# Attention with transposed queries and block-diagonal keys, ahead of a routed expert layer

### What is the reference?

```python
q = (query @ Wq.T + bq).reshape(B, T, H, D).transpose(0, 2, 1, 3)
k = (key @ Wk.T + bk).reshape(B, S, H, D).transpose(0, 2, 1, 3)
v = (value @ Wv.T + bv).reshape(B, S, H, D).transpose(0, 2, 1, 3)
scores = jnp.einsum('bhtd,bhsd->bhts', q, k) * scale + attn_mask[None, None, :, :]
scores = jnp.where(pad, -jnp.inf, scores)
scores = scores + spatial_bias + directional_bias      # both are the same tensor here
out = jnp.einsum('bhts,bhsd->bhtd', jax.nn.softmax(scores, axis=-1), v)
...
x = x + tanh(g_xattn[0]) * xattn(layernorm(x), ctx, ctx, ...)    # out @ Wo.T + bo
x = x + tanh(g_ffn[0]) * ffn(layernorm(x), ...)
# ffn: expert_idx = argmax(x @ Wr.T + br); relu(x @ W1.T + b1) @ W2.T + b2 of that expert
```

### What does the change do?

The queries and keys are projected with the weights as the stationary operand, so that they come out transposed and in f32 (`qT`, `k_ps`). VectorE writes the keys, with their bias, into `kblk`, which holds four copies, each masked to one head of every 32 rows; a product of 32 rows and 256 columns then gives the scores of four heads of a batch. The padding mask moves out of the product into a mask for each pair, which GpSimd adds to the bias in place of `halfmask`. The values are projected once for both batches. In the value product the probabilities are the weights, and its output needs no transpose. The first normalisation has its statistics taken four pairs at a time in steps -1 and 1 to 7. GpSimd masks the bias of pair n - 1 before it splits the maxima of pair n - 2. No slots of 25 rows, `arr`, `arrT`, `oU` or bias product of the queries and keys is left.

```diff
-        tokT_ps, qk_ps = b4[:, 0:256], b4[:, 0:256]
-
-        o_ps = b5[:, 0:256]
-        arr_ps = b5[:, :].bitcast(F16).rearrange("p (a g t) -> p a g t", a=2, g=G)
-
-        pv_ps = b6[:, 0:256].rearrange("p (g b t) -> p g b t", g=2, b=2)
+        tokT_ps, q_ps, k_ps = b4[:, 0:256], b4[:, 0:P], b5[:, 256:384]
+
+
+        o_ps = b6[:, 0:256].rearrange("p (r c) -> p r c", c=32)[:, :, 0:18]
...
+        masks = free[:, 0:NP * T].rearrange("p (i s) -> p i s", s=T)
+        pads = free[:, NP * T:NP * T + NP * T // 2].bitcast(U8).rearrange("p (i h s) -> p i h s", h=2, s=T)
...
+                p = n - 6
+                if not live(p):
                     return
-                norms = row[:, slot, W_MEAN:W_MEAN + 8].rearrange("p (w c) -> p w c", c=4)[:, first:end]
-                mean, var, rs = (norms[:, :, c] for c in range(3))
-                shift, cols = shifts[:, slot, first:end], slice(0, end - first)
-                done = n + 2 if not isinstance(n, int) else min(n + 2, NP + 7)
-                if live(n - 6):
-                    wait(pool, "ln2_meanvar", n - 5)
-                    wait(pool, "row_set", n - 9)
-                if live(n + 1):
-                    wait(pool, "ln1_meanvar", n + 2)
-                    wait(pool, "xn_set", n - 2)
-                nc.gpsimd.tensor_tensor(rs, var, eps[:, cols], ALU.add).then_inc(s("ln_var"), 1)
-                nc.gpsimd.tensor_tensor(shift, mean, minus[:, cols], ALU.mult).then_inc(s("ln_minus"), 1)
-                wait(pool, "ln_var", done)
-                nc.gpsimd.tensor_tensor(rs, rs, power[:, cols], ALU.pow).then_inc(s("ln_pow"), 1)
-                wait(pool, "ln_minus", done)
-                wait(pool, "ln_pow", done)
+                mean, var, rs = (row[:, slot, W_MEAN + c:W_MEAN + c + 1] for c in range(3))
+                shift = shifts[:, slot:slot + 1]
+                wait(pool, "ln2_meanvar", p + 1)
+                wait(pool, "row_set", n - 9)
+                nc.gpsimd.tensor_tensor(rs, var, eps[:, 0:1], ALU.add).then_inc(s("ln_var"), 1)
+                nc.gpsimd.tensor_tensor(shift, mean, minus[:, 0:1], ALU.mult).then_inc(s("ln_minus"), 1)
+                wait(pool, "ln_var", p + 1)
+                nc.gpsimd.tensor_tensor(rs, rs, power[:, 0:1], ALU.pow).then_inc(s("ln_pow"), 1)
...
+            def token_roots(part):
+
+                mean, var, rs, shift = (ln1[:, VB * part:VB * part + VB, c] for c in range(4))
+                pool.wait_ge(s("ln1_meanvar"), VB * part + VB)
+                nc.gpsimd.tensor_tensor(rs, var, eps[:], ALU.add).then_inc(s("ln1_var"), 1)
+                nc.gpsimd.tensor_tensor(shift, mean, minus[:], ALU.mult).then_inc(s("ln1_minus"), 1)
+                pool.wait_ge(s("ln1_var"), part + 1)
+                nc.gpsimd.tensor_tensor(rs, rs, power[:], ALU.pow).then_inc(s("ln1_pow"), 1)
+                pool.wait_ge(s("ln1_minus"), part + 1)
+                pool.wait_ge(s("ln1_pow"), part + 1)
+                nc.gpsimd.tensor_tensor(shift, shift, rs, ALU.mult).then_inc(s("ln1_rstd"), 1)
...
+                    wait(pool, f"bias{b}", (p - b) * 16 + 32)
+                    wait(pool, "masks_set", masks_by(p))
+                    wait(pool, "score_set", p - 1)
+                    nc.gpsimd.tensor_tensor(bias_m[:, b], bias_in[:, b],
+                                            masks[:, p:p + 1, :].to_broadcast([P, H, T]),
+                                            ALU.add).then_inc(s("bias_masked"), 1)
...
+            act.dma_start(pads.rearrange("p i h s -> p (i h s)"), pad.rearrange("(a b) s -> a (b s)", a=1).to_broadcast([P, B * T])
+                          ).then_inc(s("ld_pads"), 16)
...
-                p = n - 4
-                if live(p):
-                    b = (par - 4) % 2
-
-                    wait(act, "pv_done", p + 1)
-                    wait(act, "o_done", p - 1)
-                    nc.scalar.copy(oU[:, b], b6[:, 0:256]).then_inc(s("oU_set"), 1)
...
-                    wait(act, "qk_done", p - 1)
-                    nc.scalar.copy(xnT[:, b], tokT_ps[:, 0:P]).then_inc(s("tokT_set"), 1)
-                    nc.scalar.copy(ctxT[:, b],
-                                   tokT_ps[:, P:2 * P].rearrange("p (b c s) -> p b c s", b=2, c=1)
-                                   .to_broadcast([P, 2, 2, T])).then_inc(s("tokT_set"), 1)
+                    wait(act, "k_done", p - 1)
+                    nc.scalar.copy(tokT_sb[:, b].rearrange("p a t -> p (a t)"), tokT_ps).then_inc(s("tokT_set"), 1)
...
-                    wait(act, "arr_done", p + 1)
+                p = n
+                if live(p):
+                    b = par
+
+                    wait(act, "q_done", p + 1)
                     wait(act, "score_done", p - 1)
-                    nc.scalar.copy(arrT[:, b], arr_ps).then_inc(s("arrT_set"), 1)
-                p = n
-                if live(p):
-                    b = par
-
-                    wait(act, "qk_done", p + 1)
-                    wait(act, "arr_done", p - 1)
-                    q, k = (qk_ps[:, c * P:(c + 1) * P].rearrange("p (h d) -> p h d", d=D) for c in range(2))
-                    nc.scalar.copy(arr[:, b, 0, :, 0:16].rearrange("p h (c d) -> p h c d", c=2),
-                                   q.rearrange("p h (c d) -> p h c d", c=1).to_broadcast([P, H, 2, D])
-                                   ).then_inc(s("hi_set"), 1)
-                    nc.scalar.copy(arr[:, b, 1, :, 0:8], k).then_inc(s("hi_set"), 1)
-                    nc.scalar.copy(arr[:, b, 1, :, 16:24], k).then_inc(s("hi_set"), 1)
-                    nc.scalar.copy(arr[:, b, 1, :, 24], at(pad_tok, p).to_broadcast([P, H])).then_inc(s("pad_put"), 1)
+                    if p == 0:
+                        act.wait_ge(s("bq_set"), 1)
+                    nc.scalar.activation(qT[:, b], q_ps, ACT.Identity, bias=bqk_col[:, 0:1]).then_inc(s("qT_set"), 1)
...
-                    for h in range(2):
-                        half = slice(h * T, h * T + T)
-                        nc.scalar.copy(vblk[half, phase, :, :, 9 * h:9 * h + 8], v_ps[half, :, :, h, :]
-                                       ).then_inc(s("v_set"), 1)
+                    for c in range(2):
+                        for h in range(2):
+                            nc.scalar.copy(vblk[h * T:h * T + T, phase, :, c, 9 * h:9 * h + 8],
+                                           v_ps[c * T:c * T + T, :, h, :]).then_inc(s("v_set"), 1)
...
-                split(bqk[:, 1:3, :].rearrange("p a c -> p (a c)"), slice(P, 3 * P), "adds_qk")
                 dve.wait_ge(s("pad_set"), 1)
+                v.tensor_copy(keepb[:], keep[:]).then_inc(s("keepb_set"), 1)
+                dve.wait_ge(s("half_set"), 1)
+                dve.wait_ge(s("ld_pads"), 16)
+                mask_keys(0)
+
+            def mask_keys(part):
+
+                first, end = mask_part(part)
                 for h in range(2):
                     half = slice(h * T, h * T + T)
-                    src = keep[half, :].rearrange("p (i b) -> p i b", b=2)[:, :, h]
-                    v.tensor_scalar(pad_tok[half, :], src, -PAD_K, PAD_K, ALU.mult, ALU.add).then_inc(s("pad_set"), 1)
-                v.tensor_copy(keepb[:], keep[:]).then_inc(s("keepb_set"), 1)
-                v.tensor_scalar(halfmask[:], halfmask[:], 0.5, None, ALU.mult).then_inc(s("half_set"), 1)
+                    v.scalar_tensor_tensor(out=masks[half, first:end, :], in0=pads[half, first:end, h, :], scalar=PAD,
+                                           in1=halfmask[half, :].rearrange("p (a s) -> p a s", a=1)
+                                           .to_broadcast([T, end - first, T]),
+                                           op0=ALU.mult, op1=ALU.add).then_inc(s("masks_set"), 1)
...
-                    v.bn_stats(stats[:, par], tile_of(x_all, p)).then_inc(s("ln1_stats"), 1)
...
-                    wait(dve, "hi_set", 3 * n + 3)
-                    for c, at_lo in enumerate((16, 8)):
-                        v.tensor_tensor(arr[:, b0, c, :, at_lo:at_lo + 8],
-                                        qk_ps[:, c * P:(c + 1) * P].rearrange("p (h d) -> p h d", d=D),
-                                        arr[:, b0, c, :, 0:8], ALU.subtract).then_inc(s("lo_set"), 1)
+                    wait(dve, "k_done", n + 1)
+                    v.scalar_tensor_tensor(
+                        out=kblk[:, b0],
+                        in0=k_ps.rearrange("p (j t) -> p j t", j=1).to_broadcast([P, G, P]),
+                        scalar=bqk_col[:, 1:2],
+                        in1=in_slot[:].rearrange("p (j t) -> p j t", t=1).to_broadcast([P, G, P]),
+                        op0=ALU.add, op1=ALU.mult).then_inc(s("kblk_set"), 1)
...
+            def token_statistics(part):
+
+                if part < 2:
+                    dve.wait_ge(s("ld_x0" if part == 0 else "ld_x"), 16)
+                wait(dve, "ln1_meanvar", VB * part)
+                for slot in range(VB):
```

(131 more changed lines are left out.)

91 lines of the change are left out of this document (38 added, 53 removed).

### What does the profiler show before the change?

One profiled execution on the slowest core, in us unless ns is written; L12 is line 12 of the kernel. 1 busy time (PEld: TensorE's weight loads), 2 busy tenths in 40 slices (PEclk: granted clock), 3 DMA queues, 4 the chain that ended last, 5 costly groups with the idle time before them and its releaser, 6 DMA issues. The chain is left out here.

```text
span 350.8 us, 13528 instructions
## 1 busy us (share of the span) xinstructions
PE 301.8 (86%) x4499; PEld 258.3 (74%) x4499; DVE 267.8 (76%) x888; ACT 227.4 (65%) x707; POOL 209.8 (60%) x359
## 2 busy tenths in 40 slices
PE   0496899999999999999999998676679999999990
PEld 0384678787887887878878877565569899899980
DVE  4667477787888999999899989849666777777750
ACT  1363688999999998998999998447023444444430
POOL 7334866768777777787787777635303454444442
PEclk9996999999999999999999999989668999999997
DMA  5991649798796785865846744000321222222200
GB/s 115 169 225 40 108 76 164 131 157 153 137 159 133 148 171 112 166 125 103 128 78 122 113 74 81 10 20 24 89 56 35 69 58 65 71 65 70 60 26 0
DMA packets 89106, 34.24 MB, mean 98 GB/s; under 512 B 70312, under 2 KB 86074, under 8 KB 89040
## 3 DMA queue, kind: packets, MB, share of 16 engines
q1 hardware_dynamic: 84896, 28.50, 43.3%
q0 software_dynamic: 2272, 4.33, 4.4%
q10 hardware_dynamic: 1872, 0.54, 0.8%
HBM read 28.41 MB, written 5.41 MB: 96 GB/s over the span
## 5 line engine op out<-in xcount | busy, mean ns | idle before, releaser
L456 POOL TENSOR_TENSOR bias_m<-bias_in,halfmask 128x1024 f32<-128x1024 f32 x32 | 75.4, 2358 | 0.0
L480 POOL DMA_INDIRECT out_dram<-ffn_tiles,tile_in x39 | 37.8, 970 | 57.2 <-DVE ffn_tiles L1019 54.1
L1125 PE MATMUL scoreT_ps<-ident,score 128*128 128x128 f32 x256 | 49.4, 286 | 0.5 <-issue 0.4
L1127 PE MATMUL scoreT_ps<-maxT,pick 128*128 128x128 bf16 x256 | 47.4, 224 | 0.0
L1322 PE MATMUL bank<-w2T,ffn_tiles 128*128 x312 | 46.0, 291 | 0.0
L653 ACT CAST ffn_tiles<-bank 128x128 f16<-128x128 f32 x39 | 10.3, 266 | 53.0 <-PE bank L1296 53.0
L434 POOL DMA_INDIRECT routed_rows<-row_out,dest x32 | 33.1, 1033 | 19.0 <-issue 17.6
L782 DVE SCALAR_TENSOR_TENSOR score<-bias_m,score_ps 128x1024 f32<-128x1024 f32 x32 | 39.0, 1220 | 2.9 <-POOL bias_m L456 2.6
L1125 PEld LDWEIGHTS scoreT_ps<-ident,score 128*128 128x128 f32 x256 | 37.1, 145 | 4.6 <-issue 1.2
L1322 PEld LDWEIGHTS bank<-w2T,ffn_tiles 128*128 128x128 f32 x312 | 38.5, 194 | 2.7
L805 DVE TENSOR_REDUCE negmax<-score 128x16 f32<-128x1024 f32 x32 | 38.7, 1210 | 0.1
(11 more groups left out here) (217 smaller groups left out, 914.4 us busy)
## 6 DMA issues: line engine op xcount, KB each, us to landing
bias_in<-in_fside_Bx16xSxS_dram SPq DMA_DIRECT2D x64, 256.0 KB, 4.7
tile_in<-routed_rows SPq DMA_DIRECT2D x39, 68.0 KB, 1.8
ctx_in<-in_ctx_dram SPq DMA_DIRECT2D x32, 64.0 KB, 4.3
w1raw<-in_L_ffn_W_dram SPq DMA_DIRECT2D x8, 256.0 KB, 4.3
w2raw<-in_L_ffn_W_dram SPq DMA_DIRECT2D x8, 256.0 KB, 4.0
out_dram<-ffn_tiles,tile_in POOLq DMA_INDIRECT x39, 2.2
routed_rows<-row_out,dest POOLq DMA_INDIRECT x32, 4.0
routed_rows<-filler SPq DMA_DIRECT2D x5, 68.0 KB, 1.9
```

The costliest lines, as they stand in the source:

```text
L456: nc.gpsimd.tensor_tensor(bias_m[:, b], bias_in[:, b], halfmask[:, :].rearrange("p (a s) -> p a s", a=1).to_broadcast([P, H, T]), ALU.add) ...
L480: nc.gpsimd.indirect_dma_start(out=out_rows, out_offset=bass.IndirectOffsetOnAxis(ap=tile_in[:, buf, W_ID:W_ID + 1].bitcast(U32), axis=0), ...
L1125: mm(o, score[:, b, 2 * r:2 * r + 2, :].rearrange("p h s -> p (h s)"), ident[:], is_transpose=True, start=True, stop=False, skip_group_che ...
L1127: last = mm(o, pick[:, r, :], maxT[:, b], start=False, stop=True, skip_group_check=True)
```

### How long did it take before?

| | |
|---|---|
| median of three runs | 352.36 us (351.14 to 354.18) |
| profiled execution: its time, its span | 352.51 us, 350.8 us |
| busy over the span: PE, DVE, ACT, POOL | 301.8, 267.8, 227.4, 209.8 us |
| the same from 140 to 180 us (inside the pair loop) | 38.12, 37.35, 36.58, 30.77 us of 40 |
| VectorE L885, `ranked`, 128x8, mean from 100 to 170 us | 1010 ns |
| first and last instruction of one GpSimd L456 `bias_m` near 150 us | 149.19, lasts 2.36 us |
| expert tiles | from about 259 us to the end |

### What happened to the run time?

Change in run time: +2.8%.

| | before | after |
|---|---|---|
| median | 353.27 us (351.14 to 355.32, 4 runs) | 363.01 us (360.83 to 365.57, 4 runs) |
| ratio after to before | | 1.0279, 95% interval 1.0184 to 1.0374 |
| profiled execution, its span | 352.51 us, 350.8 us | 362.74 us, 360.9 us |
| busy PE, DVE, ACT, POOL | 301.8, 267.8, 227.4, 209.8 us | 313.2, 264.3, 171.8, 215.6 us |

The kernel became slower by about 10 us, where a gain of 16 us was forecast. ScalarE did lose a quarter of its busy time, and TensorE's grew by 11 us.

A forecast was written before the change was run, and what follows sets the result against it. TensorE was to set the pace: 5.05 + 0.45 + 0.45 = 5.95 us a pair, saving 13 us over 32 pairs; the start gains 3 to 5, early crowding returns 2. Forecast 337 us, range 320 to 356.

The forecast's parts named there:

- The start: Before the pair loop: the bias split and the order maxima-before-masking leave, worth 3 to 5 us.
- Statistics and masks in the first eight pairs: Early attention loop: they crowd VectorE and give back 2 us of the gain.
- The steady step: One pair of the attention loop: 5.95 us with TensorE setting the pace, a gain of 0.4 us.
- below 5.5: VectorE's busy time a pair in us, from 5.97, with fewer statistics and subtractions and a shorter `ranked`.
- two terms that grow: TensorE, per pair: f32 scores 1.1 us against 0.63, probabilities as weights 1.2 against 0.76.
- The 1.3 us that leave TensorE: Per pair: output transposes with wait, array transposes, half the value product and the bias product go; 5.05 us remain.
- the 0.52 of the output transposes and their wait: TensorE, per pair: two output transposes and their wait go, 0.28 + 0.24 us.
- The way to the other side: TensorE: two score products overlap, probability weights paced by columns; step 6.45 to 6.8, kernel about 362 us; slower over 1%: 0.15.
- 2.0 + 1.5 us in place of 1.4: TensorE, per pair: score products and probability weights if only two score products overlap and columns pace the weights.
- the 5.05 us that remain: TensorE's time a pair after about 1.3 us leave its 6.05 us busy, before the growing products are added.

### Why was the prediction wrong?

The main cause of the loss is the first normalisation, taken four pairs at a time, whose batch in step 1 waits for nearly all of `x` and whose roots GpSimd waits for in the same step. With that part alone put back, the changed kernel took 353.24 us against 352.94 before (ratio 0.9977, 0.993 to 1.0025). With that part alone added to the kernel before, it took 360.59 us (ratio 1.0212, 1.014 to 1.0284). The change as a whole took 363.01 us.

**The start was forecast to gain 3 to 5 us; it lost 6.** The prediction looked at what left VectorE's setup and did not ask what the new batch waits for. The batch in step 1 needs the load of the last 28 pairs of `x`, which lands at 24.6 us, and VectorE and then GpSimd stand behind it: 6.14 us idle, and the first bias addition at 32.98 us in place of 26.89. The changed kernel with the normalisation of each pair put back has it at 24.95 us, so the rest of the change does gain some 2 us there. Most of what the wait for `x` leaves of these 8.0 us is one 64x128 cast on VectorE. It took 2.40 us, for 0.22 in other kernels, beside the bias mask that GpSimd could begin only once it had the batch's statistics (28.33 us, ending with the cast).

**Statistics and masks in the first eight pairs were priced at 2 us; the changed kernel takes 5.4 us more than before from the first addition to the ninth.** With the normalisation put back 4.0 of the 5.4 us are still there, so the batches account for 1.4 of them; what makes the 4.0 was not tried by itself. All told the batches cost about 3.3 us besides the wait for `x` (the changed kernel is 9.4 us behind the one with the normalisation put back at the ninth pair, and 6.1 are that wait). The prediction took them for work on VectorE. What they cost is waiting. GpSimd waits for VectorE's four aggregates (4.3 us in four waits between 40 and 81 us), and masks the bias late. With only GpSimd's part moved one step later, and VectorE's batches where they were, the first addition came 2.4 us earlier, the steps from the fifth pair on were 6.03, 6.04 and 6.15 us, and the kernel took 359.35 us. With the same batches spread over the loop, one in four steps and just before their need, it took 369.08: a batch cost 2.8 us there. In that place the chain is seen whole. GpSimd waits 2.64 us for the aggregates and holds back the roots of the second normalisation, ScalarE waits 2.0 us for these ahead of its exponential, and TensorE 1.4 us for the exponential. The late bias mask also stretched the 128x8 `ranked` instruction on VectorE to 2.62 us, from 0.22, and the clock fell in the step after, to 0.77.

**The steady step was forecast at 5.95 us, a gain of 0.4; it is 6.27, a gain of 0.09.** VectorE and ScalarE were relieved much as forecast (5.23 us busy for "below 5.5", 4.01 for 3.5), and TensorE does set the pace now. Its two terms that grow were sized well: scores and value product together take 2.33 us, forecast 2.3. Two other things failed:

- The 1.3 us that leave TensorE were all subtracted; only 1.03 left. The stretch from the first transpose of a pair to that of its scores lost 0.30 us (1.33 to 1.03), not the 0.52 of the output transposes and their wait. The scores must wait for ScalarE's copy of the transposed maxima, which ends at 150.48 us in one pair of the changed kernel, with the first of them starting at 150.62, and what still stands between does not fill that time. The value, query and key products with what stood before them lost 0.66 us (1.59 to 0.93), not 0.80; another 0.07 went in the part between. TensorE's busy time went up, from 6.05 to 6.19 us a pair. The two lines of the kernel before on which the 1.33 us rest:

```profile
150.64 0.33 PE L1081 MATMUL bank<-ident,xn 128*128 128x128 f32 x1
...
151.97 0.27 PE L1125 MATMUL scoreT_ps<-ident,score 128*128 128x128 f32 x1
```

- The 6.36 us of before were not set by TensorE, as the sum supposed, but by a loop between VectorE and GpSimd. Timeline of VectorE in the kernel before:

```profile
150.50 1.07 DVE L885 SCALAR_TENSOR_TENSOR ranked<-logit,top,step_e 128x8 f32<-128x8 f32 x1
...
152.16 1.22 DVE L782 SCALAR_TENSOR_TENSOR score<-bias_m,score_ps 128x1024 f32<-128x1024 f32 x1
...
153.79 1.21 DVE L805 TENSOR_REDUCE negmax<-score 128x16 f32<-128x1024 f32 x1
...
158.52 1.22 DVE L782 SCALAR_TENSOR_TENSOR score<-bias_m,score_ps 128x1024 f32<-128x1024 f32 x1
```

and of GpSimd:

```profile
149.19 2.36 POOL L456 TENSOR_TENSOR bias_m<-bias_in,halfmask 128x1024 f32<-128x1024 f32 x1
...
155.09 0.21 POOL L444 TENSOR_TENSOR maxparts<-negmax,nought 128x16 bf16<-128x16 f32 x1 [0.64 <-DVE negmax L805]
...
155.55 2.36 POOL L456 TENSOR_TENSOR bias_m<-bias_in,halfmask 128x1024 f32<-128x1024 f32 x1
```

From the bias addition (152.16) it is 1.63 us to the maxima, 1.21 for them, 0.55 until GpSimd has split them and masks the bias, 2.36 for the mask, with whose end `ranked` ends (151.57 against 151.55 one step earlier), and 0.61 to the next bias addition: 6.36 us. The new order on GpSimd cuts this loop. With the old order put back besides the normalisation of each pair, the step went from 6.27 to 6.36 us again (and the kernel from 353.24 to 360.56, of which 3.0 us lie in the loop); and the kernel before kept 6.36 us when VectorE had a pair's statistics less to do. Once this loop is cut, TensorE's own pace of 6.27 us, with 6.19 of them busy, is the limit, only 0.09 us below.

**The way to the other side that was named** (only two score products overlap, 362 us) gave nearly the measured time for the wrong reason. The products do overlap: 16 records of 256 columns in 1.18 us, where 0.125 us per 128 columns would make 4.0 one after another. The sum of that case was also wrong: with 2.0 + 1.5 us in place of 1.4, the 5.05 us that remain become 7.15, not 6.45 to 6.8, and the kernel some 25 us slower than before. That it came near 363 us was luck.

In sum, 6.1 us lost at the first bias addition, 5.7 more up to the eighth, 2.9 given back by the shorter steps and 1.1 lost behind the loop make the 10.1 us between the spans.

Two things stay open. One is the 4.0 us that the early steps lose against before even without the batches. The other is the clock behind the loop. Three of the kernels had a clock of 0.72 or less in the first 20 us there: the one with the batches one step later, the one with the old order on GpSimd, and the one with a batch every four steps. They took 4.5 to 6.2 us more behind the loop than the kernel with the normalisation put back, with the same instructions. Their medians, 362.88, 360.56 and 369.08 us, hold that loss too, and it was not tried by itself.

### What carries over to other kernels?

Work that is gathered in batches has to be asked, engine by engine, what its first piece waits for and who stands behind it in program order; its busy time says little. Before a gain on the fullest engine is counted, find the loop of waits that makes the step: here a mask on GpSimd and a tiny instruction on VectorE closed it, and TensorE was only close behind. A piece that two engines share is better placed so that the second engine takes it up one step after the first.

### What was not expected of the hardware?

- A 128x8 instruction on VectorE with both inputs in SBUF (`ranked`) took 0.22 us by itself and up to 2.62 us beside GpSimd's bias mask; whenever it took over 0.3 us it ended within 0.04 us of the mask. The longest, 2.61 and 2.62 us, have a record that begins 0.2 us ahead of the mask's. The Trainium skill, page "SBUF — State Buffer", section "SBUF: two separate sides", says that a VectorE operation with two SBUF inputs and a GpSimd operation that reads SBUF exclude each other for the whole instruction; the trace agrees in that the small instruction came to its end only with the mask. A cast of 64x128 from one input was held too (2.40 us for 0.22), while reductions of 128x1024 beside the same mask kept 1.21 us.
- A step in which TensorE idled for 1.5 of 7.63 us was followed by one at a granted clock of 0.77 on average, between its levels of 1.2 and 2.4 GHz, which took 7.36 us where the next took 6.28. Here the short wait was paid twice.
- Eight f32 products of 32 rows and 64 columns, in groups of four in different corners of the array, ran 3.4 times as fast as one after another (1.18 us against an estimate of 4.0 from full-width records of the kernel before). The Trainium skill, page "TensorE: Matmul & The Clock Gate", section "Part 3: Packing small matmuls — row/col tiling", gives 3.07 times for four tiles of 32 rows side by side; the trace, with two such strips by two halves of the columns, is a little above it.
